# First FFN of a fused Flamingo block: second products of six experts in 512 and 256 columns instead of three times 256

### What does this kernel compute?

```python
x = x + jnp.tanh(g_xattn[0]) * _L0_xattn_ref(_layernorm(x), ctx_2048, mask_BxS2_bk0)
x = x + jnp.tanh(g_ffn[0])   * _L0_ffn_ref(_layernorm(x), ...)     # the change acts here
x = x + jnp.tanh(g_xattn[1]) * _L1_xattn_ref(_layernorm(x), ctx_2048, ctx_2048)
x = x + jnp.tanh(g_ffn[1])   * _L1_ffn_ref(_layernorm(x), ...)

def _L0_ffn_ref(...):                     # D = 256, F = 1024, E = 8, K = 2
    gate_probs = softmax(x @ gate_w + gate_b)
    weights, selected = top_k(gate_probs, K)         # comb: weights / sum, 0 elsewhere
    h = gelu(einsum('nd,edf->enf', x, w1) + b1[:, None, :])
    expert_out = einsum('enf,efd->end', h, w2) + b2[:, None, :]
    return einsum('ne,end->nd', comb, expert_out)
```

### What does the change do?

The second products of experts 0 to 5 (units 0 to 11) go through `multiply_down`, as the second FFN's do: 512 columns (hidden high by both parts of the weights) into both halves of the bank, and 256 columns (hidden low by weights high) into the upper half. `x_rows` is now 512 values wide: its lower half is `xs`, its upper half starts at zero. `add_expert` multiplies and adds 512 values for these experts, and after expert 5 one more operation adds the upper half into `xs`. Experts 6 and 7 stay as they were. `x_low`, used later, takes the place of the upper half.

```diff
+WIDE_EXPERTS = E0 - 2
...
-        x_rows = sb("x_rows", [P, D])
-        xs = x_rows[:]
+        x_rows = sb("x_rows", [P, 2 * D])
+        xs, xs_low = x_rows[:, 0:D], x_rows[:, D:2 * D]
+        x_low = xs_low
...
-        x_low = sb("x_low", [P, D])
...
-                down_together(v, v, ps_o[expert % 2][:, 0:D], part == 0, part == PER_EXPERT0 - 1)
+                if expert < WIDE_EXPERTS:
+                    pe.wait_ge(w_lo, v + 1)
+                    multiply_down(v, CHUNKS, split[:, v % SPLIT_SLOTS], ps_o[expert % 2], part == 0,
+                                  part == PER_EXPERT0 - 1)
+                else:
+                    down_together(v, v, ps_o[expert % 2][:, 0:D], part == 0, part == PER_EXPERT0 - 1)
...
-                nc.vector.scalar_tensor_tensor(xs, ps_o[e % 2][:, 0:D], comb0[:, e:e + 1], xs, ALU.mult, ALU.add
-                                               ).then_inc(added, 1)
+                width = 2 * D if e < WIDE_EXPERTS else D
+                nc.vector.scalar_tensor_tensor(x_rows[:, 0:width], ps_o[e % 2][:, 0:width], comb0[:, e:e + 1],
+                                               x_rows[:, 0:width], ALU.mult, ALU.add).then_inc(added, 1)
                 dve.wait_ge(added, e + 1)
+                if e == WIDE_EXPERTS - 1:
+                    link(nc.vector.tensor_tensor(xs, xs, xs_low, ALU.add))
...
+            nc.vector.memset(xs_low, 0.0)
```

More of the change, by code:

```diff
@@ L761, in _ @@
             dve.wait_ge(var_ready, 3)
-            nc.vector.tensor_scalar(x_low[:], xs, mean_var[:, 0:1], None, ALU.subtract).then_inc(x_low_ready, 1)
+            nc.vector.tensor_scalar(x_low, xs, mean_var[:, 0:1], None, ALU.subtract).then_inc(x_low_ready, 1)
             dve.wait_ge(x_low_ready, 1)
```

### Where does the old version spend its time?

How to read it: one execution, slowest core, us unless ns; L and a number is a source line. 1 busy time by engine, 2 the same in 40 slices (tenths; PEclk the granted TensorE clock), 3 DMA queues, 4 the chain that set the end, 5 groups by cost and what they waited for, 6 DMA issues and landing times.

```text
span 146.4 us, 2911 instructions; the slowest of 8 cores (145.6 to 146.4 us)
## 1 busy us (share of the span) xinstructions
PE 141.5 (97%) x1098; PEld 135.3 (92%) x1098; DVE 112.0 (76%) x198; ACT 92.8 (63%) x173; POOL 4.9 (3%) x14
## 2 busy tenths in 40 slices
PE   7989999999999999979999999999999999999992
PEld 7979999999999999967999999999999999999992
DVE  0447999979997887864689987698777767777762
ACT  3157976657777677718669865867665566666330
POOL 2101400000000000010100000000000000000000
PEclk9999999999999999999999999999999999999999
DMA  4999999999999999999999999999999999500001
GB/s 118 209 318 342 316 342 345 329 338 365 351 325 340 360 337 333 346 313 327 345 345 327 345 358 336 336 356 338 342 349 336 345 356 328 187 0 0 0 4 36
DMA packets 6721, 41.80 MB, mean 286 GB/s; under 512 B 748, under 2 KB 1332, under 8 KB 2100
## 3 DMA queue, kind: packets, MB, share of 16 engines
q1 hardware_dynamic: 6480, 41.36, 84.1%
q10 hardware_dynamic: 228, 0.27, 0.7%
HBM read 41.49 MB, written 0.13 MB: 284 GB/s over the span
## 4 chain that ended last, share of the span: by engine, by line
PE 96%; DVE 2%; issue 0%; ACT 0%; DVEq 0%
PE ps_up L310 47%; PE ps_o L349 14%; PE ps_o L351 7%; PE ps_o L338 6%; PE ps_o L339 6%; PE ps_o L340 6%; PE ps_up L276 3%; PE ps_up L324 2%; PE ps_m L372 1%; PE ps_a L386 1%; PE ps_up L454 1%; PE ps_o L397 1%; PE ps_up L444 0%; PE ps_up L418 0%; PE ps_a L447 0%; PE ps_up L407 0%
## 5 line engine op out<-in xcount | busy, mean ns | idle before, releaser
L310 PE MATMUL ps_up<-xt,weights_sb 128*128 128x128 f32 x592 | 71.9, 275 | 0.0
L310 PEld LDWEIGHTS ps_up<-xt,weights_sb 128*128 128x128 f32 x592 | 69.0, 192 | 0.9
L609 DVE TENSOR_TENSOR split<-weights_sb,split 128x1024 fp32r<-128x1024 f32 x38 | 46.2, 1220 | 2.3 <-ACT split L485 2.2
L485 ACT ACTIVATE split<-weights_sb 128x1024 fp32r<-128x1024 f32 x38 | 40.1, 1057 | 4.2 <-DMA weights_sb<-in_w_pairs 4.2
L349 PE MATMUL ps_o<-split,hid_hi 128*128 128x512 f32 x84 | 31.8, 413 | 0.0
L619 DVE TENSOR_TENSOR hid_lo<-hid,hid_hi 128x512 fp32r<-128x512 f32 (+1 forms) x38 | 26.0, 685 | 1.6 <-ACT hid_hi L495 1.0
L518 ACT ACTIVATE act_sb<-ps_up 128x512 f32<-128x512 f32 x21 | 12.5, 595 | 17.6 <-PE ps_up L310 17.6
L351 PE MATMUL ps_o<-split,hid_lo 128*128 128x256 f32 x84 | 23.4, 279 | 0.0
L684 DVE TENSOR_TENSOR hid<-act_sb,comb_t 128x512 f32<-128x512 f32 x21 | 14.5, 691 | 10.7 <-ACT act_sb L518 10.7
L507 ACT ACTIVATE hid<-ps_up,packed 128x128 f32<-128x128 f32 x60 | 17.1, 369 | 8.7 <-PE ps_up L310 8.5
L338 PE MATMUL ps_o<-split,hid_hi 128*128 128x256 f32 x68 | 20.3, 298 | 0.0
(11 more groups left out here) (151 smaller groups left out, 85.2 us busy)
## 6 DMA issues: line engine op xcount, KB each, us to landing
weights_sb<-in_w_pairs SPq DMA_DIRECT2D x36, 1024.0 KB, 25.8
weights_sb<-in_w_pairs SPq DMA_DIRECT2D x2, 512.0 KB, 27.8
sh_up_sb<-in_w_sh_up SPq DMA_DIRECT2D x1, 768.0 KB, 28.2
weights_sb<-in_w_first SPq DMA_DIRECT2D x1, 512.0 KB, 6.6
weights_sb<-in_w_last SPq DMA_DIRECT2D x1, 512.0 KB, 23.7
sh_down_sb<-in_w_sh_down SPq DMA_DIRECT2D x1, 384.0 KB, 29.2
packed<-in_pack ACTq DMA_DIRECT2D x1, 190.0 KB, 3.6
packed<-in_pack SPq DMA_DIRECT2D x1, 128.0 KB, 3.4
```

Source lines behind the costliest of these rows:

```text
L310: m = nc.tensor.matmul(dst[:, c * S:(c + 1) * S], up_of(v)[:, k, c * P:(c + 1) * P], (xr_t if v == 0 else xt)[:, k, :], start=k == 0, stop ...
L485: nc.scalar.activation(split[:, v % SPLIT_SLOTS, 0, :], down_of(v), ACT.Copy).then_inc(w_hi, 1)
L609: nc.vector.tensor_tensor(split[:, slot, 1, :], down_of(v), split[:, slot, 0, :].bitcast(F32), ALU.subtract).then_inc(w_lo, 1)
```

### What were the times without the change?

| what | value |
|---|---|
| time, median of 3 runs | 149.68 us (149.47 to 150.19) |
| the profiled execution's own time | 148.34 us |
| its span (slowest core) | 146.4 us |
| spans of the 8 cores | 145.6 to 146.4 us |
| granted TensorE clock | 1.0 on seven cores, 0.999 on one |
| busy: TensorE, its weight loads | 97%, 92% |
| busy: VectorE, ScalarE, GpSimd | 76%, 63%, 3% |
| chain that ended last | 96% TensorE |
| read from HBM | 41.49 MB, 284 GB/s over the span |

### What happened to the run time?

New time over old: 1.0041, so close to no change.

The changed kernel took 150.17 us (median of 22 runs), the kernel before 149.71 us (22 runs). The ratio is 1.0041, with a 95% interval of 1.0028 to 1.0054: slower by 0.4%, or about 0.6 us (0.0041 x 149.71). The quotient of the two medians alone is 1.0031, 0.5 us, which lies in the same interval.

The account below looks back on a forecast made before the run. TensorE was taken to bound the kernel in both FFNs. Twelve units at 0.04 us give 0.5 us, with VectorE's added work causing TensorE no wait: 149.2 us, 0.3% less, range 148.6 to 149.9 us.

Parts of the forecast that it names:

- What bounds the kernel, and the gain a unit: Both FFNs: TensorE bounds, matmul to matmul; 0.04 us won on each of 12 units, 0.5 us, all on the path.
- The size of VectorE's work: Additions of 512 values at 0.75 us against 0.48, so six cost 1.6 us more; last sum about 0.4 us.
- at most some 0.3 us reach that part, and TensorE still waits for nothing: End of first FFN: of VectorE's longer addition and sum, at most 0.3 us delay unit 15's low hidden values; no TensorE wait.
- The slack at the deadline: Unit 15's low hidden values done at 61.63 us, its second product starting near 62.1 us.
- The 0.4 us of idleness: VectorE sat idle for 0.4 us between the longer addition and sum and unit 15's low hidden values.
- run ahead: Weights: their bytes stay the same and their transfers run ahead; no size given.
- the right way to a slower time: VectorE's extra work and TensorE's earlier need delay last hidden values or a bank's release: about 150.1 us; chance of slower 0.12.

### Why was the prediction wrong: VectorE's last deadline had less slack than was read?

The prediction was 149.2 us, 0.3% less; the change made the kernel 0.41% slower (interval 0.28% to 0.54%), about 0.6 us.

**The main cause** is VectorE's added work at the end of the first FFN. VectorE must deliver the last unit's low hidden values before TensorE can make the last product, and the change puts 0.26 us of longer addition (0.74 against 0.48 us) and a new sum of 0.42 us ahead of them. With VectorE's added work alone, the products left as they were, the kernel was 0.60% slower (0.37% to 0.84%). With the products changed and VectorE's work left as it was, it was not slower (ratio 0.9987, 0.9964 to 1.0010). With the whole change, but the 0.42 us sum moved into a stretch in which VectorE is idle, it took as long as before (0.9995, 0.9969 to 1.0020). These three ratios are to the kernel before on one chip; the changed kernel itself was measured against it apart from them.

**What bounds the kernel, and the gain a unit: right.** The forecast took 3.22 us for a unit with three matmuls of 256 columns and 3.18 us with 512 and 256, 0.5 us over 12 units. The changed kernel's units are 3.18 us apart. The columns stay the same, so almost nothing is won: the weight load that the change removes had already been hidden behind the matmuls. The Trainium skill states this overlap in "TensorE: Matmul & The Clock Gate", Step-by-step: what each phase is for: the next tile's weights load while the current matmul runs. The trace agrees: before the change weight loads are busy for 92% of the span and matmuls for 97%, so they run at the same time. Whether the full 0.5 us reaches the end stays open: with TensorE's part alone, 0.13% was measured, 0.2 us, with an interval that holds both none and all of it.

**The size of VectorE's work: right.** The 512-value addition was estimated at 0.75 us and took 0.74, the sum at 0.4 and took 0.42. The Trainium skill, "VectorE: DVE Perf Modes", section on the TRN2 errata, gives an fp32 `tensor_tensor` addition of N values (N + 151) cycles of 0.96 GHz. By it 256 more values would be an estimated 267 ns. The operation here is a multiplication and an addition in one, with an operand in PSUM, and the trace agrees for its 256 more values, with 0.74 - 0.48 = 0.26 us.

**The failed step: "at most some 0.3 us reach that part, and TensorE still waits for nothing".** In the changed kernel's trace all eight cores wait for the last hidden values, for 0.4 to 1.2 us. Three things were wrong with the step.

1. The slack at the deadline was read too large. The forecast took the hidden values as done at 61.63 us and the product as due near 62.1 us, 0.5 us later. In TensorE's timeline, on that slowest core of before, the product's first matmul starts at 61.97 us:

```profile
61.97 0.28 PE L338 MATMUL ps_o<-split,hid_hi 128*128 128x256 f32 x1
```

That is 0.34 us after the values. Wherever TensorE waited for them, in the changed kernel and with VectorE's added work alone, it started 0.14 to 0.15 us after they were done. So only 0.2 us of slack were left, less than the 0.3 us that the forecast itself let through. TensorE's own gain, up to 0.5 us, would bring the product forward and take from the same slack; the forecast left that out too. How much this adds was not isolated, and the loss does not need it: with VectorE's added work alone there is no such gain, and the kernel was 0.60% slower. There the product came 0.14 to 0.15 us after the values on all eight cores, so the slack was used up on each.
2. The 0.4 us of idleness that was to absorb most of the cost was taken as fixed. This is the row on the slowest core of before, VectorE's timeline, ahead of unit 15's hidden values:

```profile
60.47 0.43 DVE L627 CAST hid_hi<-hid 128x512 fp32r<-128x512 f32 x1 [0.42 <-ACT hid L507]
```

It exists only when the weights land early enough. ScalarE waited for transfers of weights seven times in the first FFN on that same core of before, by 0.3 to 1.0 us each time: the transfers did not "run ahead". When unit 13's or 14's weights are 1 to 3 us later, as on the slowest core after (57.0 us), VectorE has no idle time left, and 0.26 + 0.42 = 0.68 us arrive in full. On that core 1.43 us were lost at the last product; the other 0.75 us, an estimate, are the late weights themselves. The time is that of the slowest of eight cores, so the worst core counts and not the one whose rows were read.
3. A second deadline was not priced: the bank that expert 4 takes over from expert 2. In the changed kernel's trace four cores wait there for 0.2 to 0.9 us, with VectorE's part alone two cores, and with TensorE's part alone none. The longer addition is only 0.26 us of such a wait. On the core with 0.9 us VectorE had stood idle for 1.8 us just before, until late weights had been split.

The prediction named the right way to a slower time (later last hidden values, or a later bank), and 150.1 us for it, but gave it a chance of only 0.12. How much of the loss the bank's wait makes was not isolated. The sum's move alone brought the time back to that of before while three cores still had the bank's wait (0.3 to 0.7 us), so it is likely the smaller part, as far as an interval of 0.9969 to 1.0020 can tell.

**A rival that fell:** that wide matmuls slow the transfers. In the traces the weights of unit 14 reached ScalarE at 54.8 to 57.0 us after the change, against 54.0 to 54.4 us before. But with the old products and VectorE's work alone they came at 54.0 to 55.1 us, with the new products alone at 54.3 to 55.3 us, and the latter kernel was not slower. With the whole change but the sum moved they came at 54.0 to 55.0 us. So two kernels with all the wide matmuls had them no later than 55.3 us, about as with the old products. Why most cores of the changed kernel's profiled execution got them later still, one as late as 57.0 us, is open; it may be peculiar to that execution.

### What carries over to other kernels?

Before an operation goes onto a second engine, take the slack at each point where the two engines meet, from starts in the timelines of both, and subtract the time from a result to its user where that user does wait for it (0.15 us here). Take it on the slowest core and with late transfers. A gain on the bounding engine draws on the same slack as the cost on the other, so subtract it too; here the cost alone was enough. A small operation whose result is needed late (here a sum of 0.42 us) belongs where its engine waits for the bounding one, not where that one will soon wait for it. Moving it helps only if it leaves a stretch that runs back to back, not if it moves within it: with the last long addition and the sum one step earlier, both still in such a stretch, the ratio was 1.0020 (1.0002 to 1.0037).

### What did the runs show that I had not expected?

The landing of one and the same 1 MB transfer varies more than the whole effect under study: unit 14's weights came at 53.9 to 57.0 us over the cores of the six traces (53.9 to 55.3 us without the changed kernel's), while the change cost 0.6 us. The slack that one profiled execution shows, here one quicker than all 22 timed runs of its kernel, is therefore a poor measure of the slack that the kernel usually has.

The list of waits shows only part of a used-up slack. With VectorE's added work alone it has a wait for the hidden values on one core, while on all eight the last product starts 0.14 or 0.15 us after the values, as it does where it waits.
